# A transformer block on one Trainium2 chip: query and output products of the second attention block over 128 rows plus a stacked tail

### Which function is being tuned?

```python
# x: (64, 128, 160), ctx: (64, 120, 96); the last 4 rows of ctx are ca
x = first_block(x, ctx)
residual = x
query = x @ Wq                                   # 128x160 @ 160x160 per sequence
hs = mha(query, enc @ Wk, enc @ Wv)              # 8 heads, 116 keys
ca_q1 = einsum('btc,th->bch', ca, Wq_ca)[:, indices, :]
ca_hs1 = mha(ca_q1, residual, residual)
ca_hs2 = mha(ca_hs1 @ Wq, ca @ Wk_ca, ca @ Wv_ca)
out = (hs + ca_hs2) @ Wout + b_out + residual
```

### What was edited?

`x` and `hs` are now turned as their first 128 columns and a stack of four 32-column copies of their last 32 columns, in the order high, low, high, low (high is the value rounded to fp32r, low the rest). GpSimd makes the stack in `split_tail` (a cast and a subtraction, 128x64 each). The weights' last 32 rows are stacked to match, high for the first two slots and low for the last two, once, by `split_weights` on GpSimd. Each product becomes one fp32 product over 128 rows and one fp32r product over the 128 stacked rows. The copies from PSUM become two of 128x128 each. `turn_x` and `turn_hs` now wait for GpSimd's stack. The buffers for x's stack and the turned x are those of the first block; the weight pack holds the pieces in the new form, with the two-piece form of Wout kept for the product that folds the context's values.

```diff
@@ -76,8 +76,8 @@
 SELF_PIECES = [("wq0", 3 * D), ("wq_raw", 3 * D), ("wo0", D), ("wo1", D)]
 CROSS_PIECES = [("wq0", D), ("wq_raw", D), ("wkv", 2 * D), ("wo0", D), ("wo1", D)]
 FF_PIECES = [("w1", 2 * FF), ("w1_raw", 2 * FF), ("w2", FT * D), ("b1", 2 * FT)]
-LAST_PIECES = [("wqa_a", D + 32), ("wqa_b", D + 32), ("wkv", 2 * D), ("wvca", D), ("vmask", 2 * HL * CA), ("spread", N),
-               ("wout", 2 * D), ("wkca", D), ("kmask_a", HL * CA), ("kmask_b", HL * CA), ("wqT_a", D), ("wqT_b", D), ("own", HL)]
+LAST_PIECES = [("wqa", D + 32), ("wqa_raw", D + 32), ("wkv", 2 * D), ("wvca", D), ("vmask", 2 * HL * CA), ("spread", N),
+               ("wout", D), ("wout_raw", D), ("wout_ab", 2 * D), ("wkca", D), ("kmask_a", HL * CA), ("kmask_b", HL * CA), ("wqT_a", D), ("wqT_b", D), ("own", HL)]
...
...
@@ -1101,9 +1101,7 @@
         return ctx.enter_context(nc.semaphore(f"{name}_l"))
     W = M.last_w
-    wqa = W.piece("wqa_a", LA), W.piece("wqa_b", LB)
     wkv, E = W.piece("wkv", C), W.piece("spread", C)
-    wout = W.piece("wout", LA).rearrange("p (t n) -> p t n", t=2)
     own = W.piece("own", 96)
     PAIRS, SLOT, CAK, CAR = HL // 2, 64, 96, 98
     RING, V_BUFS, K_BUFS = 6, 4, 3
@@ -1120,9 +1118,11 @@
     negmax, parts, mT = sb("negmax", [N, 2, 2 * HL]), sb("parts", [N, 2, 2 * HL], F32R), sb("mT", [4 * HL, 2, N])
     numS, num1S = sb("numS", [128, 2 * N]), sb("num1S", [128, 2 * C])
     rec, rec1 = sb("rec", [N, HL]), sb("rec1", [C, HL])
-    hs, hs1 = sb("hs", [N, D]), sb("hs1", [C, D])
-    hsT, hs1T = sb("hsT", [LA, 2, 2 * N]), sb("hs1T", [LA, 2 * C])
-    xT = sb("xT", [LA, 2 * N])
+    hs, hs_tail, hs1 = sb("hs", [N, D]), sb("hs_tail", [N, 4, D1], F32R), sb("hs1", [C, D])
+    hsT, hs_tailT, hs1T = sb("hsT", [128, 2, N]), sb("hs_tailT", [128, 2, N], F32R), sb("hs1T", [LA, 2 * C])
+    x_tail, xT, x_tailT = attn.tail, attn.hT, attn.hsT
+    wqas, wouts = sb("wqas", [128, D + 32], F32R), sb("wouts", [128, D], F32R)
+    x_split, hs_split, wqa_split, wout_split = (sem(n) for n in ("x_split", "hs_split", "wqa_split", "wout_split"))
     p2, sum2, max2 = sb("p2", [C, 3, 32]), sb("sum2", [C, 2, HL]), sb("max2", [C, HL])
     p2T, yt = sb("p2T", [128, N]), sb("yt", [N, 2, D])
@@ -1148,10 +1148,10 @@
     stored = [sem("stored0"), sem("stored1")]
     S, T, PV, PV1, TURN, PRJ = M.ps[0:2], M.ps[2:4], M.ps[4], M.ps[5], M.ps[6], M.ps[7]
-    num, numT_ps, hsT_ps = PV[:, 0:2 * N], PV[:, 256:512], PV[0:LA, 0:2 * N]
+    num, numT_ps, hsT_ps = PV[:, 0:2 * N], PV[:, 256:512], PV[:, 0:2 * N]
     num1, num1T_ps, hs1T_ps, s2_ps = PV1[:, 0:2 * C], PV1[0:C, 192:448], PV1[0:LA, 0:2 * C], PV1[0:C, 448:480]
     OUT = TURN[:, 0:D]
-    QK, KV, xT_ps, maxT_ps = PRJ[:, 0:D + 32], PRJ[0:NE, 192:512], PRJ[0:LA, 0:2 * N], PRJ[0:4 * HL, 0:N]
+    QK, KV, xT_ps, maxT_ps = PRJ[:, 0:D + 32], PRJ[0:NE, 192:512], PRJ[:, 0:2 * N], PRJ[0:4 * HL, 0:N]
     scale = DL ** -0.5
     K_PART, Q_PART, K1_PART = range(3)
@@ -1282,7 +1282,36 @@
+    def split_tail(pool, tail, out, done, j):
+
+        pool.tensor_copy(out[:, 0::2, :], tail.unsqueeze(1).broadcast_to([N, 2, D1])).then_inc(done, 1)
+        pool.wait_ge(done, 2 * j + 1)
+        pool.tensor_tensor(out[:, 1::2, :], tail.unsqueeze(1).broadcast_to([N, 2, D1]),
+                           out[:, 0:1, :].bitcast(F32).broadcast_to([N, 2, D1]), ALU.subtract).then_inc(done, 1)
+
+    def split_x(pool, j):
+        pool.wait_ge(ffn.x_ready, j + 1)
+        if j >= 2:
+            pool.wait_ge(x_turned, j - 1)
+        split_tail(pool, M.X[:, j, D0:D], x_tail[:, j % 2], x_split, j)
+
+    def split_weights(pool):
+        W.wait(pool)
+        stack_weight(pool, W.piece("wqa_raw"), wqas[:, :], wqa_split, 0)
+        pool.wait_ge(wqa_split, 2)
+        stack_weight(pool, W.piece("wout_raw"), wouts[:, :], wout_split, 0)
+        pool.wait_ge(wout_split, 2)
+
     def gpsimd(pool):
+        def split_hs(j):
+            pool.wait_ge(hs_ready, j + 1)
+            if j >= 1:
+                pool.wait_ge(hs_turned, j)
+            split_tail(pool, hs[:, D0:D], hs_tail, hs_split, j)
+
+        def split_x_at(j):
+            split_x(pool, j)
+
         def split_max(j):
             pool.wait_ge(s_reduced, 4 * (j + 1))
             if j >= 1:
@@ -1323,12 +1352,14 @@
             pool.tensor_tensor(M.X[:, j, :], M.X[:, j, :], M.BIAS[:, 3, :], ALU.add).then_inc(bias_added, 1)
         def order(i, at):
+            if i >= -1:
+                at(split_x_at, i + 3)
             at(place_ca, i + 1)
             at(copy_xpad, i + 1)
             at(split_max, i + 1)
+            at(split_hs, i)
             at(place_keys, i + 2)
-        W.wait(pool)
         stages(order, -2, B)
@@ -1403,7 +1434,8 @@
             act.wait_ge(hs_turned, j + 1)
             if j >= 2:
                 act.wait_ge(out_done, j - 1)
-            act.activation(hsT[:, j % 2, :], hsT_ps, ACT.Copy).then_inc(hsT_ready, 1)
+            act.activation(hsT[:, j % 2, :], hsT_ps[:, 0:N], ACT.Copy).then_inc(hsT_ready, 1)
+            act.activation(hs_tailT[:, j % 2, :], hsT_ps[:, N:2 * N], ACT.Copy).then_inc(hsT_ready, 1)
         def exp2(j):
             act.wait_ge(max2_ready, 2 * (j + 1))
@@ -1446,7 +1478,8 @@
         dve.wait_ge(x_turned, j + 1)
         if j >= 1:
             dve.wait_ge(projected, j)
-        dve.tensor_copy(xT[:, :], xT_ps).then_inc(xT_ready, 1)
+        dve.tensor_copy(xT[:, :], xT_ps[:, 0:N]).then_inc(xT_ready, 1)
+        dve.tensor_copy(x_tailT[:, :], xT_ps[:, N:2 * N]).then_inc(xT_ready, 1)
     def low_halves(dve, j):
         if j == 0:
@@ -1559,7 +1592,7 @@
     def turn_x(pe, j):
-        pe.wait_ge(ffn.x_ready, j + 1)
+        pe.wait_ge(x_split, 2 * (j + 1))
         if j == 0:
             ffn.bank_free(pe, B)
         else:
@@ -1567,21 +1600,22 @@
             pe.wait_ge(v_copied, j)
         if j >= 5:
             pe.wait_ge(p2T_ready, j - 4)
-        for t in range(2):
-            last = pe.transpose(xT_ps[:, N * t:N * t + N], M.X[:, j, LA * t:LA * t + LA], M.ident[:, :])
-        last.then_inc(x_turned, 1)
+        pe.transpose(xT_ps[:, 0:N], M.X[:, j, 0:D0], M.ident[:, :])
+        pe.transpose(xT_ps[:, N:2 * N], x_tail[:, j % 2].rearrange("p k d -> p (k d)").bitcast(F32), M.ident[:, :])\
+          .then_inc(x_turned, 1)
     def kv(pe, j):
-        pe.wait_ge(xT_ready, j + 1)
+        pe.wait_ge(xT_ready, 2 * (j + 1))
         if j >= 2:
             pe.wait_ge(mT_ready, j - 1)
         pe.matmul(KV, M.ctxT[:, j, 0:NE], wkv, start=True, stop=True)
     def project(pe, j):
-        pe.wait_ge(xT_ready, j + 1)
-        for t in range(2):
-            last = pe.matmul(QK, xT[:, N * t:N * t + N], wqa[t], start=(t == 0), stop=(t == 1))
-        last.then_inc(projected, 1)
+        pe.wait_ge(xT_ready, 2 * (j + 1))
+        if j == 0:
+            pe.wait_ge(wqa_split, 2)
+        pe.matmul(QK, xT[:, :], W.piece("wqa"), start=True, stop=False)
+        pe.matmul(QK, x_tailT[:, :], wqas[:, :], start=False, stop=True).then_inc(projected, 1)
     def turn_stack(pe, j, part):
         pe.wait_ge(low_ready, 3 * j + part + 1)
@@ -1626,7 +1660,7 @@
         def turn_max(j):
             pe.wait_ge(parts_ready, 2 * (j + 1))
             if j + 2 < B:
-                pe.wait_ge(xT_ready, j + 3)
+                pe.wait_ge(xT_ready, 2 * (j + 3))
             else:
                 pe.wait_ge(p2T_ready, j - 2)
                 pe.wait_ge(low_ready, 3 * B)
@@ -1662,7 +1696,7 @@
                 if j == 0:
                     pe.wait_ge(ffn.x_ready, B)
                 else:
-                    pe.wait_ge(hsT_ready, j)
+                    pe.wait_ge(hsT_ready, 2 * j)
             elif n == 2:
                 pe.wait_ge(xpad_copied, j + 1)
                 if j >= 1:
@@ -1689,10 +1723,10 @@
             last.then_inc(num1_turned, 1)
         def turn_hs(j):
-            pe.wait_ge(hs_ready, j + 1)
-            for t in range(2):
-                last = pe.transpose(hsT_ps[:, N * t:N * t + N], hs[:, LA * t:LA * t + LA], M.ident[:, :])
-            last.then_inc(hs_turned, 1)
+            pe.wait_ge(hs_split, 2 * (j + 1))
+            pe.transpose(hsT_ps[:, 0:N], hs[:, 0:D0], M.ident[:, :])
+            pe.transpose(hsT_ps[:, N:2 * N], hs_tail[:, :, :].rearrange("p k d -> p (k d)").bitcast(F32), M.ident[:, :])\
+              .then_inc(hs_turned, 1)
         def turn_hs1(j):
             pe.wait_ge(hs1_ready, j + 1)
@@ -1717,12 +1751,14 @@
             pe.matmul(PRJ[p2_rows(j), 0:N], p2[:, 2, :], E[:, :], start=True, stop=True).then_inc(p2_turned, 1)
         def project_main(j):
-            pe.wait_ge(hsT_ready, j + 1)
+            pe.wait_ge(hsT_ready, 2 * (j + 1))
             pe.wait_ge(turned_copied, 3 * min(j + 5, B))
             if j + 5 > B:
                 pe.wait_ge(y_ready, j)
-            for t in range(2):
-                pe.matmul(OUT, hsT[:, j % 2, N * t:N * t + N], wout[:, t, :], start=(t == 0), stop=False)
+            if j == 0:
+                pe.wait_ge(wout_split, 2)
```

(15 more changed lines are left out.)

### Where does the old version spend its time?

The page is one execution under the profiler, slowest core; times in us unless marked ns, Lnnn a source line. Parts: engine busy times, 40 slices in busy tenths (PEclk is TensorE's granted clock), DMA queues, the critical chain, the costliest instruction groups (busy, mean ns, idle before and its releaser), DMA issues.

```text
span 291.9 us, 6510 instructions; the slowest of 8 cores (288.0 to 291.9 us)
## 1 busy us (share of the span) xinstructions
PE 257.9 (88%) x2056; PEld 174.6 (60%) x2056; DVE 177.9 (61%) x489; ACT 165.1 (57%) x395; POOL 113.2 (39%) x294
## 2 busy tenths in 40 slices
PE   0684689999999999999999979899999999999863
PEld 0352444656656666666544557888876777776542
DVE  5656266666787767778677345343655876866221
ACT  8154247656567766666656554256546776684510
POOL 4551122144445545445444224500656665445000
PEclk9999599999999999999999999999999999999965
DMA  6319353345444333333322010001213322332000
GB/s 153 139 45 217 85 136 88 99 111 138 125 116 109 88 104 76 87 94 91 88 59 49 3 40 1 2 0 34 70 40 73 70 63 45 83 83 50 27 11 24
DMA packets 37201, 22.00 MB, mean 75 GB/s; under 512 B 7792, under 2 KB 35952, under 8 KB 37168
## 3 DMA queue, kind: packets, MB, share of 16 engines
q1 hardware_dynamic: 37168, 21.59, 30.4%
HBM read 6.00 MB, written 0.66 MB: 23 GB/s over the span
## 4 chain that ended last, share of the span: by engine, by line
PE 60%; DVE 4%; issue 3%; SPq 2%; ACT 2%; DMA 1%; POOL 0%; DVEq 0%; ACTq 0%; POOLq 0%
PE bank L730 6%; PE bank L703 4%; PE bank L719 4%; PE bank L1078 4%; PE bank L1675 3%; PE bank L692 3%; PE bank L1583 2%; PE bank L758 2%; PE bank L1725 2%; PE bank L1600 2%; PE bank L1063 2%; PE bank L1730 2%; PE bank L1622 2%; PE bank L1578 1%; PE bank L1064 1%
## 5 line engine op out<-in xcount | busy, mean ns | idle before, releaser
L569 DVE TENSOR_REDUCE negmax_a<-bank 128x4 f32<-128x512 f32 (+1 forms) x80 | 53.0, 670 | 29.5 <-PE bank L703 28.1
L499 ACT ACTIVATE pT_a<-bank 128x512 f32<-128x512 f32 (+1 forms) x80 | 47.8, 598 | 20.3 <-PE bank L719 19.7
L703 PE MATMUL bank<-kB_a,turned_a 128*128 128x512 f32 (+1 forms) x80 | 39.7, 501 | 6.2 <-DMA kB_a<-turned_a 5.7
L491 ACT ACTIVATE turned_a<-bank 128x512 fp32r<-128x512 f32 (+1 forms) x48 | 24.7, 528 | 36.0 <-PE bank L692 36.0
L730 PE MATMUL bank<-pT_a,vpad_a 128*32 128x128 f32 (+1 forms) x640 | 33.9, 285 | 0.0
L719 PE MATMUL bank<-qB_a,turned_a 128*128 128x512 f32 (+1 forms) x80 | 30.7, 416 | 0.3 <-DMA qB_a<-mT_a 0.3
L703 PEld LDWEIGHTS bank<-kB_a,turned_a 128*128 128x128 f32 x80 | 15.2, 191 | 18.4 <-issue 14.9
L1300 POOL TENSOR_TENSOR k1B_l<-k1d_l,last_pack_sb 96x1024 fp32r<-96x1024 f32 x8 | 15.2, 1894 | 27.6 <-ACT k1d_l L1354 27.6
L730 PEld LDWEIGHTS bank<-pT_a,vpad_a 128*32 128x32 f32 (+1 forms) x640 | 12.7, 108 | 20.7 <-issue 17.5
L122 POOL TENSOR_TENSOR veps<-MV,eps 128x1 f32<-128x1 f32 (+2 forms) x19 | 3.8, 199 | 49.0 <-DVE MV L603 44.2
L1470 DVE TENSOR_REDUCE negmax_l<-bank 128x4 f32<-128x464 f32 (+1 forms) x32 | 20.4, 657 | 3.8 <-PE bank L1618 3.7
(11 more groups left out here) (206 smaller groups left out, 635.5 us busy)
## 6 DMA issues: line engine op xcount, KB each, us to landing
kB_a<-turned_a SPq DMA_DIRECT2D x64, 80.0 KB, 2.2
qB_a<-turned_a SPq DMA_DIRECT2D x64, 80.0 KB, 2.2
qB_l<-qd_l SPq DMA_DIRECT2D x16, 128.0 KB, 2.5
kB_l<-kd_l SPq DMA_DIRECT2D x16, 116.0 KB, 2.4
ff_pack_sb<-in_ff_pack SPq DMA_DIRECT2D x4, 320.0 KB, 3.5
last_pack_sb<-in_last_pack SPq DMA_DIRECT2D x3, 240.0 KB, 2.9
VEC<-in_vectors SPq DMA_DIRECT2D x1, 640.0 KB, 8.0
out<-yt_l SPq DMA_DIRECT2D x8, 80.0 KB, 1.7
```

Of the source, the lines that this page charges most:

```text
L491: act.activation(blocks.turned[:, j % T_BUFS, a:b, :], bank[:, 0:128 * (b - a)].rearrange("p (g n) -> p g n", n=N), ACT.Copy).then_inc(tur ...
L499: act.activation(pT[0:keys(j), n % RING, :], T[n % 2][0:keys(j), :], ACT.Exp, scale=scale).then_inc(p_ready, 1)
L569: dve.tensor_reduce(negmax[:, j % 2, 4 * g:4 * g + 4], src, AX.X, ALU.max, negate=True).then_inc(s_reduced, 1)
L703: pe.matmul(S[n % 2][:, 0:4 * keys(j)], blocks.turned[:, j % T_BUFS, g, :], blocks.kB[:, j % 2, g, :, 0:keys(j)], start=True, stop=True).t ...
```

### How fast was the old version?

| what | value |
|---|---|
| time, median of 3 runs | 296.51 us (295.45 to 296.76) |
| the profiled execution: its time, span of its slowest core | 294.1 us, 291.9 us |
| spans of the 8 cores | 288.0 to 291.9 us |
| granted TensorE clock, mean of each core | 0.967 to 0.972 |
| TensorE matmul busy | 257.9 us, 88% of the span |
| VectorE, ScalarE, GpSimd busy | 177.9, 165.1, 113.2 us |
| chain that ended last: share of TensorE | 60% |
| L242 GpSimd cast 128x64 to fp32r, first block | 244 ns each |
| L245 GpSimd subtraction 128x64, first block | 322 ns each |
| L1300 GpSimd spreading of the keys, 96x1024 | 1894 ns each |
| L1406 ScalarE copy of the turned hs, 80x256 | 383 ns each |
| L1449 VectorE copy of the turned x, 80x256 | 410 ns each |
| L1725 groups of the last two output products (279.01 and 286.25) | 1.22 and 1.41 us, against 0.71 us in a stage |
| TensorE's wait at 215.60 (L1649) for the DMA of the maxima | 0.17 us |

### What was predicted before the run?

TensorE was taken to set the pace in the second block; savings of 2.4 us (queries), 2.0 us (outputs) and 0.5 us (last two outputs) make 4.9 us, less some 1.5 us lost: 3.4 us, so 293.1 us, range 291.3 to 296.5.

### Faster or slower?

New time over old: 0.9887, so faster.

The changed kernel took 293.23 us (median of 21 runs, 290.86 to 297.39), the kernel before, run beside it, 296.76 us; the ratio is 0.9887, 95% interval 0.9865 to 0.9909, or about 3.4 us less. Over the timed executions of the changed kernel the mean span of a core was 289.1 us and that of the slowest core 291.2 us; over those of the kernel before in a later series 291.3 and 294.1 us. The mean granted clock was 0.972 against 0.965. A program on all cores is in some executions some per cent slower at a lower clock; such executions (3 of 21 and 8 of 31) are left out of these means and of the ratios. The time is longer than the slowest core's span, by 1.75 to 1.85 us in the changed kernel and by 2.11 to 2.20 us in the kernel before: 0.36 us of the gain lies outside the spans.

A forecast was written before the change was run, and what follows sets the result against it.

The forecast's parts named there:

- The size of a product's saving: Second block, TensorE: 0.3 us saved for each of 8 queries, 0.25 us for each of 8 output products.
- The split of hs: GpSimd's cast and subtraction ahead of hs's turn, some 0.6 us with the gap: hidden, stack ready before TensorE turns hs.
- Some 1.5 us would be lost in the first stages and in waits of the drain: Some 1.5 us of the 4.9 us sum lost in the first stages and in waits of the drain.
- the maxima's DMA: First stages: TensorE already waited 0.17 us for this DMA, one reason given for the 1.5 us loss.
- the keys behind the split of hs: GpSimd spreads keys from 246.1 instead of 244.84, ending at 248.0, close to scores needing them some 0.3 us later.
- what was put down for it: Drain: 0.5 us more saved for the last two output products, whose groups took 1.22 and 1.41 us.
- The slower outcome named as the strongest other way: Fuller GpSimd delays keys and maxima 0.7 us beyond savings in six stages; about 300 us; slower given chance 0.08.

### Why was the prediction right, and where its terms were off?

**What decides the time.** The gain, ratio 0.9887 or 3.4 us, comes from TensorE's shorter products, in a pipeline where TensorE sets the pace of most stages. Each product had two fp32 multiplications of two records each; now it has one such and one fp32r multiplication of one record, over the stacked last 32 columns. With everything of the change kept, but these two stacked products done in fp32 on the same bits, the kernel took 296.64 us, ratio 1.0018 to before, and a full stage, one with a query and an output product, 8.73 us instead of 8.31 (8.70 before). That the time would fall, and by about 3.4 us, was right, and so was the mechanism; how the 3.4 us come together was not as predicted (below).

**The size of a product's saving was too large.** The prediction took a saving of 0.3 us for a query and 0.25 us for an output product, from starts of rows in the first block, where a product has the stacked form already. A full stage shows 0.75 to 0.52 and 0.64 to 0.46 us: 0.23 and 0.18. With the query product alone changed a full stage lost 0.21 us, with the output product alone 0.17 us, with both 0.39 us. The starts of overlapping records lean on each other; the first block's 0.35 us for a stacked product of 160 columns was 0.46 us here. Over the 16 products the two sizes make 4.4 us in the prediction and 3.3 us by these rows. The fp32r record is not cheap in proportion to its columns: cut to half its columns it saved about 0.02 us. The Trainium skill, page TensorE: Matmul & The Clock Gate, section Back-to-back issue gap, says that the spacing of matmuls is set by both the weight load and the product; that the columns matter so little here agrees with it, though no run isolates the load.

**The split of hs is hidden where expected.** The prediction had GpSimd's new work on hs, the attention result, done long before TensorE turns hs. In a full stage hs was ready at 246.53, GpSimd's split of it into high and low parts lasted from 246.60 to 247.25, and hs was turned at 248.14. That step held in the stages that have an output product between.

**Some 1.5 us would be lost in the first stages and in waits of the drain: the size was right, the place in part.** A stage is counted from one turning of the row maxima to the next; seven such intervals lie ahead of the drain, in which the last products are done. Ahead of the drain stand eight query products and five output products, at 0.23 and 0.18 us an estimated 2.7 us of savings; 1.3 us arrived. Intervals 2 and 3, which have a query but no output product, grew from 7.68 to 7.83 and from 7.72 to 7.94 us, although the query was 0.23 us shorter: some 0.8 us lost. Interval 7, with two output products, went from 8.29 to 8.33 us: another 0.4 us lost, where the prediction saw nothing. The rows of interval 3, core 4, kernel before and kernel after, each from its turned maxima on:

```profile
227.19 0.28 PE L1634 MATMUL bank<-ident,parts_l 128*32 128x128 f32 x1
230.51 0.47 PE L1649 MATMUL bank<-qB_l,kd_l 128*116 128x256 f32 x2
231.19 0.48 PE L1649 MATMUL bank<-qB_l,kd_l 128*116 128x256 f32 x2
231.51 0.40 PE L1622 MATMUL bank<-k1B_l,cad_l 96*96 96x512 f32 x1
```

```profile
228.55 0.28 PE L1668 MATMUL bank<-ident,parts_l 128*32 128x128 f32 x1
231.93 0.47 PE L1683 MATMUL bank<-qB_l,kd_l 128*116 128x256 f32 x2
232.61 0.48 PE L1683 MATMUL bank<-qB_l,kd_l 128*116 128x256 f32 x2
233.09 0.45 PE L1656 MATMUL bank<-k1B_l,cad_l 96*96 96x512 f32 x1
```

```profile
230.79 0.35 POOL L1289 TENSOR_TENSOR hs_tail_l<-hs_l,hs_tail_l 128x64 fp32r<-128x64 f32 x1
231.09 1.89 POOL L1329 TENSOR_TENSOR k1B_l<-k1d_l,last_pack_sb 96x1024 fp32r<-96x1024 f32 x1
```

The row maxima, once turned, travel by DMA (qB_l<-mT_l) to the scores that need them (L1649 before, L1683 after). These start 3.32 us after the maxima in the one and 3.38 us in the other: the 0.23 us saved on the query is swallowed there. Then the scores of the spread keys follow 0.48 us later instead of 0.32, and start at 233.09, 0.11 us after GpSimd's spreading ended (231.09 + 1.89 = 232.98). In interval 7, same cores, the rows are:

```profile
260.91 0.28 PE L1634 MATMUL bank<-ident,parts_l 128*32 128x128 f32 x1
264.24 0.47 PE L1649 MATMUL bank<-qB_l,kd_l 128*116 128x256 f32 x2
265.23 0.40 PE L1622 MATMUL bank<-k1B_l,cad_l 96*96 96x512 f32 x1
```

```profile
261.34 0.28 PE L1668 MATMUL bank<-ident,parts_l 128*32 128x128 f32 x1
263.88 1.89 POOL L1329 TENSOR_TENSOR k1B_l<-k1d_l,last_pack_sb 96x1024 fp32r<-96x1024 f32 x1
264.66 0.46 PE L1683 MATMUL bank<-qB_l,kd_l 128*116 128x256 f32 x2
265.87 0.44 PE L1656 MATMUL bank<-k1B_l,cad_l 96*96 96x512 f32 x1
```

Again the scores behind the maxima's DMA start 3.33 and 3.32 us after the maxima, so that the saving on the first of the two output products is swallowed, and again the scores of the keys start right behind the end of the spreading (265.77), 4.53 us after the maxima instead of 4.32. On all eight cores they start 4.50 to 4.64 us after the maxima in intervals 2, 3 and 7, before 4.30 to 4.37 us. In a full stage they start later anyway, 4.9 us after the maxima, so that the spreading, over at 4.4 us, holds up nothing there.

The prediction saw both, the maxima's DMA and the keys behind the split of hs, but put no price on the second and took both for a matter of the first stages. Interval 3 is 7.93 or 7.94 us in all five kernels that split hs on GpSimd ahead of the keys, whether the query was shortened or not. Without that split it is 7.72 us in the kernel before and 7.76 us (7.68 to 8.04 by core) with the query alone changed. In the kernel with the stacked products in fp32, where nothing is saved, intervals 2, 3 and 7 are 0.15, 0.21 and 0.24 us longer than before, and on its core 4 too the scores of the keys start 4.53 us after the maxima in intervals 3 and 7. Against that kernel the shorter products are worth 0.22 us in interval 1, nothing in 2 and 3, 0.42 us in each of 4 to 6 and 0.20 us in 7. So about half of the 1.4 us was swallowed by the wait for the maxima's DMA and about half was the price of the new work. That price points to the keys; it is read from rows and not isolated, because the kernel that was to isolate it, with the split on VectorE, ran into another wait. Moving the split of x out of the way gave back 0.12 us, in interval 2 alone.

**The drain held about what was put down for it.** The prediction's sum gives the three output products of the drain 0.25 us each and 0.5 us more for the last two, 1.25 us less some waits. The last output product ran at 1.2 GHz in both kernels. On core 4, before and after:

```profile
286.25 1.41 PE L1725 MATMUL bank<-last_pack_sb,hsT_l 80*128 80x160 f32 x4 [1.77 <-DVE yt_l L1527]
287.59 0.64 PE L1717 MATMUL bank<-last_pack_sb,p_l 96*32 96x128 f32 x2
```

```profile
284.92 0.87 PE L1760 MATMUL bank<-last_pack_sb,hsT_l 128*128 128x160 f32 x2 [1.77 <-DVE yt_l L1560]
285.39 0.54 PE L1761 MATMUL bank<-wouts_l,hs_tailT_l 128*128 128x160 f32 x1
285.85 0.64 PE L1751 MATMUL bank<-last_pack_sb,p_l 96*32 96x128 f32 x2
```

From its start to the next group it went from 1.34 us (286.25 to 287.59) to 0.93 us (284.92 to 285.85). Single drains say little beyond that: on core 4 the clock fell near 279 us before and past 283 us after, and its drain took 18.4 instead of 20.7 us; on other cores of the changed kernel the clock fell at 269 us and the drain took up to 22.9 us. The means of the eight cores were 20.5 us before, 20.0 us after, 19.4 us with the output product alone changed, but also 19.9 us with the stacked products in fp32, where no product is shorter. Steadier is the mean span of a core over all timed executions of a kernel, less what its stages gained or lost ahead of the drain. That is an estimate, as the stages are read from one execution each, and the mean spans carry some 0.2 us of noise:

| kernel | mean span, us | against before | of it ahead of the drain | rest |
|---|---|---|---|---|
| before | 291.3 | | | |
| after | 289.1 | -2.3 | -1.3 | -1.0 |
| query product alone changed | 289.9 | -1.5 | -1.3 | -0.2 |
| output product alone changed | 289.9 | -1.5 | -0.2 | -1.2 |
| stacked products in fp32 | 291.9 | +0.6 | +0.7 | -0.1 |

So about 1 us is gained behind the stages where the output product is shorter, and next to nothing where it isn't. Ahead of the drain the output product brought nothing in the end: its savings in intervals 4 to 6 went on the new work in intervals 2, 3 and 7. Why the clock falls when it does isn't settled by these runs.

**That the total met the forecast is in part luck.** The mean core gained 2.3 us, not 3.4. Another 0.36 us lies outside the spans: every execution of a kernel with the stacked form of x exceeds its slowest core's span by 1.7 to 1.9 us, every one of the kernel before and of the one with the output product alone changed by 2.1 to 2.2 us. The cause is open, and it is no gain by itself, as the kernel with the stacked products in fp32 has it too. The rest, some 0.6 us, comes from the slowest core, which lay 2.1 us above the mean core instead of 2.8; with the query product alone changed it lay 3.4 us above, and the noise of each of these numbers is some 0.2 us or more, so it stays open whether that belongs to the change. The prediction had neither term; its product savings, 1.1 us too large, made up for them. The slower outcome named as the strongest other way (keys and maxima late by 0.7 us beyond the savings in each of six stages) did not come: the new work cost 0.15 to 0.24 us in three.

### What carries over to other kernels?

- Where one engine's rows follow each other without a gap, price a change by the whole span between two fixed rows of that very stage; starts of single overlapping records in another block overstated the saving by about a third (0.3 and 0.25 us for 0.23 and 0.18).
- A helper engine's work can be free in some stages and cost in others: look at every kind of stage, and at what stands behind the new work in that engine's queue (here the keys, spread 1.3 us later, which cost nothing in the stages with a query and an output product and about 0.2 us in the three others).
- Count in which stage each product stands. A saving just ahead of a wait for a DMA is lost: of the thirteen shortened products ahead of the drain three, those ahead of the scores in intervals 2, 3 and 7, brought nothing.
- Work in the drain of a kernel is worth more than that of its middle when TensorE's clock falls there: the same product saved 0.18 us at 2.4 GHz and 0.41 us at 1.2 GHz.

### What did the runs show of the hardware that was not expected?

- VectorE's cast from SBUF to SBUF, 0.19 us alone, took 1.29 us while GpSimd spread the keys, in the kernel in which VectorE split hs and TensorE's turn of hs waited for that. That kernel took 303.56 us in its one execution, 6.6 us more than the kernel before beside it and 10.3 us more than the changed kernel in another series, from which it differs in this one move. In the kernel before, VectorE's product of probabilities and reciprocals (L1518) shows the same, 675 ns in the mean; with the keys spread later it took 187 ns, which brought nothing by itself, since the kernel with the stacked products in fp32 kept that and wasn't faster. Before and after:

```profile
L1518 DVE TENSOR_TENSOR p_l<-p_l,sum_l 96x32 f32<-96x32 f32 x8 | 5.4, 675 | 0.3
```

```profile
L1551 DVE TENSOR_TENSOR p_l<-p_l,sum_l 96x32 f32<-96x32 f32 x8 | 1.5, 187 | 0.3
```

- An fp32r product of 128 stacked rows over 96 and 80 columns cost nearly what it costs over 192 and 160: 0.94 against 0.98 us for the stretch with both products.
- In the profiled execution of the changed kernel one interval of the first block, which the change does not touch, was 9.1 to 9.9 us instead of 8.7 us on all eight cores, with a wait of 0.7 us for a DMA on core 0; the kernel with the split of x moved shows 8.9 to 9.6 us there, all other kernels 8.7 to 8.8 us. Its cause stays open, and it is part of why the profiled spans lie so close.
